# The first stage of a fused transformer kernel: TensorE's wait for the weights moved behind the transpose, with 18 and 3 keep-warm matmuls in place of 22 and 7

### Which function is being tuned?

```python
# layer "sa0": 16 heads of 8 features, causal
h = _ln(x, ln1_g, ln1_b)
q = (h @ sa_wq + sa_bq).reshape(Bx, Lx, H, HD) * scale
k = (h @ sa_wk + sa_bk).reshape(Bx, Lx, H, HD)
v = (h @ sa_wv + sa_bv).reshape(Bx, Lx, H, HD)
q = _apply_rope(q, cos[:Lx], sin[:Lx])
k = _apply_rope(k, cos[:Lx], sin[:Lx])
a = _attn(q, k, v, causal=True).reshape(Bx, Lx, E)
x = x + (a @ sa_wo + sa_bo)
```

### Which lines change?

In the first layer (`n == 0`) TensorE's wait for the first weights moves from ahead of `turn` to behind it. The number of keep-warm matmuls in `turn` goes from 22 to 18, and behind the transpose from 7 to 3. The other layers stay as they are.

```diff
 WARM = {
-    "sa0": dict(turn=22, h=7, q=7, o0=6),
+    "sa0": dict(turn=18, h=3, q=7, o0=6),
...
                 start_projection(name, "q", ps_q)
-                pe.wait_ge(w_loaded[name], 16)
+                if n > 0:
+                    pe.wait_ge(w_loaded[name], 16)
                 if n > 0 and not b.get("topk"):
                     residual(n)
                 turn(n)
+                if n == 0:
+                    pe.wait_ge(w_loaded[name], 16)
                 keep_warm(name, "h", spare)
                 pe.wait_ge(h_ready, n + 1)
```

### Where does the old version spend its time?

The page is one execution under the profiler, slowest core; times in us unless marked ns, Lnnn a source line. Parts: engine busy times, 40 slices in busy tenths (PEclk is TensorE's granted clock), DMA queues, the critical chain, the costliest instruction groups (busy, mean ns, idle before and its releaser), DMA issues.

```text
span 103.2 us, 2445 instructions; the slowest of 8 cores (101.4 to 103.2 us)
## 1 busy us (share of the span) xinstructions
PE 90.6 (88%) x996; PEld 67.7 (66%) x996; DVE 48.6 (47%) x164; ACT 43.8 (42%) x130; POOL 9.7 (9%) x20
## 2 busy tenths in 40 slices
PE   0089998999699988999999997799979999999990
PEld 0066875776367575566875784477547769999990
DVE  0300669844678223664059655755365526312211
ACT  1400034320177569284726201443237337876650
POOL 7400050420020101000000120002000200000000
PEclk9999999999999999999999999999999999988888
DMA  3899999999810000000000000000000000000000
GB/s 55 153 226 208 252 410 336 299 299 349 321 57 0 0 3 6 0 0 0 6 0 0 0 6 0 0 0 0 6 0 0 6 3 0 0 0 0 6 0 25
DMA packets 2891, 7.83 MB, mean 76 GB/s; under 512 B 576, under 2 KB 1600, under 8 KB 2624
## 3 DMA queue, kind: packets, MB, share of 16 engines
q1 hardware_dynamic: 2448, 7.50, 25.0%
q10 hardware_dynamic: 432, 0.17, 0.7%
HBM read 7.60 MB, written 0.07 MB: 74 GB/s over the span
## 4 chain that ended last, share of the span: by engine, by line
PE 66%; issue 12%; DVE 12%; DMA 4%; ACT 1%; POOLq 1%; POOL 1%; SPq 0%; DVEq 0%
PE ps_s L666 9%; PE ps_s L888 8%; PE ps_s L820 7%; PE ps_s L834 6%; PE ps_q L666 5%; DMA w_sb<-in_weights 4%; PE ps_k L905 4%; PE ps_q L905 4%; DVE row_max L540 4%; PE ps_s L798 4%; PE ps_y L845 2%; PE ps_y L678 2%; PE ps_s L866 2%; DVE feat_self L495 2%; PE ps_q L713 2%
## 5 line engine op out<-in xcount | busy, mean ns | idle before, releaser
L666 PE MATMUL ps_s<-zeros 128*32 128x256 bf16 x108 | 17.3, 300 | 5.6 <-DMA w_sb<-in_weights 5.6
L666 PEld LDWEIGHTS ps_s<-zeros 128*32 128x32 bf16 x108 | 9.8, 105 | 9.8 <-issue 5.7
L453 ACT ACTIVATE hid_e<-ps_s,cols_sb 128x128 f32<-128x128 f32 x32 | 11.4, 368 | 7.6 <-PE ps_s L888 6.4
L395 ACT ACTIVATE shifted<-ps_s,row_max 128x64 f32<-128x64 f32 x24 | 5.6, 315 | 18.3 <-DVE row_max L540 18.3
L888 PE MATMUL ps_s<-feat_self,moe_sb 128*128 128x128 f32 x64 | 12.9, 293 | 0.1
L540 DVE TENSOR_REDUCE row_max<-ps_s 128x4 f32<-128x256 f32 x24 | 9.0, 417 | 4.7 <-PE ps_s L798 4.7
L820 PE MATMUL ps_s<-ident,shifted 128*128 128x128 f32 x48 | 9.2, 295 | 2.1 <-DVE shifted L546 1.6
L888 PEld LDWEIGHTS ps_s<-feat_self,moe_sb 128*128 128x128 f32 x64 | 10.3, 207 | 0.4 <-DVE feat_self L495 0.4
L403 ACT ACTIVATE probs_t<-ps_s 128x256 f32<-128x256 f32 x24 | 8.6, 385 | 2.5 <-PE ps_s L820 2.4
L552 DVE RECIPROCAL rden<-ps_s 128x64 f32<-128x64 f32 x12 | 6.7, 558 | 4.6 <-PE ps_s L834 4.3
L363 ACT ACT_TABLE_LOAD x6 | 7.7, 1283 | 2.2 <-issue 2.1
(11 more groups left out here) (139 smaller groups left out, 134.1 us busy)
## 6 DMA issues: line engine op xcount, KB each, us to landing
moe_sb<-in_moe_w SPq DMA_DIRECT2D x2, 2048.0 KB, 18.3
w_sb<-in_weights SPq DMA_DIRECT2D x5, 256.0 KB, 9.6
mlp_sb<-in_mlp_w SPq DMA_DIRECT2D x2, 512.0 KB, 9.7
w_sb<-in_weights SPq DMA_DIRECT2D x1, 384.0 KB, 6.2
w_sb<-in_weights SPq DMA_DIRECT2D x1, 128.0 KB, 4.9
tables_sb<-in_tables SPq DMA_DIRECT2D x1, 120.0 KB, 5.4
tables_sb<-in_tables SPq DMA_DIRECT2D x1, 99.0 KB, 5.0
ident<-in_identity ACTq DMA_DIRECT2D x1, 64.0 KB, 2.5
```

The lines of the kernel that those rows point to most:

```text
L453: nc.scalar.activation(hid_e[:, e % 2, c, :], ps_s[:, c, 0:P], ACT.Gelu, bias=col("moe", f"f{e}_{c}")).then_inc(expert_active, 1)
L666: mm(bank[0:BLOCK_F, 0:WARM_N], zeros16[:, :].broadcast_to([P, BLOCK_F]), zeros16[:, :].broadcast_to([P, WARM_N]), start=True, stop=True)
```

### What were the times without the change?

| what | value |
|---|---|
| time, median of 3 runs | 104.27 us (103.46 to 104.4) |
| the profiled execution | 104.96 us, span 103.2 us on its slowest core |
| spans of the 8 cores in it | 103.0, 102.7, 103.2, 103.1, 101.5, 101.5, 101.8, 101.4 us |
| mean granted TensorE clock, cores 0 to 3 and 4 to 7 | 0.977 and 0.998 or more |
| TensorE busy | 90.6 us (88% of the span) |
| VectorE, ScalarE, GpSimd busy | 48.6, 43.8, 9.7 us |

### What was predicted before the run?

The prediction took TensorE's own queue ahead of the first projection as the bound; starting the key projection at 6.35 instead of 11.17 us gave 104.27 - 4.8 = 99.5 us. It predicted 99.7 us, range 98.8 to 101.9 us.

### Faster or slower?

The edit saved 3.7% of the run time.

| | before | after |
|---|---|---|
| time, median of 4 runs each | 103.97 us (103.46 to 104.4) | 100.35 us (100.31 to 100.48) |
| spans of the 8 cores, profiled execution | 101.4 to 103.2 us | 96.4 to 98.5 us |

The ratio is 0.963, with a 95% interval of 0.959 to 0.966: 3.6 us less (the 104.27 us of the kernel before that the forecast starts from is the median of the first three of its four runs). It was forecast as 99.7 us, range 98.8 to 101.9 us.

The account below looks back on a forecast made before the run.

Parts of the forecast that it names:

- What bounds the stage: Ahead of the first projection: TensorE's own queue binds, idle until 5.60 us for weights, then 22 keep-warm matmuls (4.50 us).
- The start of the key projection: First layer: key projection can start at about 6.35 us, after cols_sb and the feat_self copy, against 11.17 us before.
- The pause for the weights: Ahead of the first projection: TensorE stops at about 5.1 us for the weights, right where the clock's rise is due.
- Slack of the later loads: Behind the first projection: later loads have slack, so the 4.8 us gain should reach the end.
- The gain of the whole program: Whole kernel: the key projection's 4.8 us earlier start reaches the end, 104.27 - 4.8 = 99.5 us.
- the clock's rise: First stage: TensorE became fast only about 4 us after its first matmul; the rise might slip a few microseconds.
- The cost of a late rise: Projections, residual and mask matmuls (3.8 us at the fast clock) stretch, losing about 2 us of gain: 101.5 us.
- The way to slower: Slow clock through the whole first stage doubles roughly 8 us of matmuls: 107.5 us; chance 0.02 of slower by over 1%.

### Why was the prediction right in direction and size, and where it was not?

**What bounds the stage: right.** It was said that ahead of the first projection TensorE is bound by its own queue, 22 and 7 matmuls of zeros that begin only when the weights land, while xhat has long been ready. This is the main cause of the gain. With the wait for the weights moved behind the transpose and the 22 and 7 left as they were, the kernel took 99.57 us against 104.63 us before (ratio 0.953), and the key projection began at 6.7 to 7.4 us in place of about 11 us. Nothing behind the first scores took it back: from the first score matmul to the end a core took 86.5 to 86.7 us, in the kernel before (its four cores at the full granted clock) as in every changed one.

**The start of the key projection: right within 0.2 us.** It was put at 6.35 us, set by the load of gain and bias (cols_sb), and 4.8 us earlier than before. On core 2 of the changed kernel it was at 6.16 us, 5.0 us earlier, but not by that path: cols_sb was there in time, and what its path waited for was the transpose. It had been put at 4.85 us and ran at 5.15 us, as xhat was done at 5.00 us and not at 4.79 us, and took 0.44 us at the slow pace. That the two came out within 0.2 us is in part luck. On four of the eight cores cols_sb did end last. Seven cores started the key projection at 6.00 to 6.50 us, core 0 at 7.05 us, since there weights and cols_sb came later.

**The pause for the weights: half right.** It was said that TensorE stops at about 5.1 us for the weights. Two cores stopped for them behind the transpose (0.46 and 0.99 us); five stopped ahead of it, for xhat (0.20 to 0.58 us).

**Slack of the later loads: not on every core.** It was said that they come early enough. The second load of the first layer's weights, which the residual's matmuls need, held core 2 up by 0.3 us. When the changed kernel was run again, on another chip, it held three cores up by 0.7 to 1.0 us: they took 4.6 to 5.0 us from the start of the key projection to the first scores, where 3.8 us is the usual figure. None of them was the slowest core, so the time doesn't show it.

**The gain of the whole program, 104.27 - 4.8 = 99.5 us: too large.** Measured were 3.6 us (103.97 to 100.35), still inside the stated range of 98.8 to 101.9 us. The gain of the usual core was taken for that of the time, which goes by the slowest of eight. The step that failed is the clock's rise. It was read off one core of before, as about 4 us after the first matmul, and treated as a date that holds for all: either it slips or it doesn't. In truth it differs from core to core. The trace of before had that already: the 22 zeros took from 4.03 us (core 4) to 4.85 us (core 3), which by the pitches of the last section is a rise 3.0 to 4.7 us after the first matmul. And with the changed kernel's 18 matmuls of zeros (0.89 to 4.91 us at the slow pace) some core had no fast clock for its projections: two and three cores in the two traced executions, one to three by the spans in the six others. Such a core then runs its projections and part of the residual at half pace, until 9 to 10 us, and ends about 1.6 us behind the rest (98.5 against 96.9 us). On core 6 nearly all of this is the clock; on core 0 it is 1.1 us, and late weights are the rest. With 22 in place of 18 and all else as in the changed kernel, no core missed it, and the time was 99.43 us against 100.6 us of the changed kernel on the same chip. So the change is two effects: the move gives 5.1 us, and the fewer zeros ahead of the transpose take 1.2 us back (measured on two chips; on that of the 1.2 us the changed kernel gained 3.8 us).

**The cost of a late rise: about 2 us foreseen, about 1.6 us measured on a core and 1.2 us of the time, but in the wrong branch.** A late rise was held for the less likely case, with 101.5 us for the whole kernel. It happened on one to three of eight cores in each of eight executions, which is enough for the time and makes it the usual case.

**The way to slower, the slow clock through the whole first stage (107.5 us): not seen.** Even with only 6 zeros ahead of the transpose, where all cores were late, the clock rose within the first stage (at about 9.6 us on core 0, 11.3 us on core 7), and the kernel was still faster than before (101.84 against 104.63 us).

**The counts by themselves** were not told apart from the move in the sum. With the old place of the wait, 18 and 3 gave 103.63 us against 104.63 us. That is not a gain that adds to the move's: with the wait moved, TensorE runs most of its zeros in time that the data need anyway. The 7 or 3 behind the transpose make no difference that is clear of noise: with 22 ahead, the ratios are 0.953 (0.949 to 0.957) and 0.952 (0.949 to 0.954), each against the kernel before on its own chip.

The Trainium skill, "TensorE: Matmul & The Clock Gate", section "Part 1: The HAM clock gate", says that the hardware watches TensorE's activity in a rhythm that is "free-running — it doesn't reset when your kernel starts". The traces agree as far as they go: with 22 and 3 zeros TensorE began at 0.89 us on all eight cores, and yet the clock came up near 3.6 us on core 2 and after 5.7 us on core 3. They show the spread, not the rhythm behind it.

**What stays open.** In the traces with the wait moved, TensorE had stopped ahead of the rise on all 14 cores that ran the whole key projection at the slow pace, and wherever it had not stopped, the clock was up by 6.9 us at the latest. But a pause ahead of the rise does not always cost. Of the cores that had run all 18 zeros at the slow pace and then waited, seven waited 0.20 to 0.71 us and were fast by the key projection; six waited 0.23 to 0.99 us and stayed slow. The length of the pause alone doesn't sort them. What is shown is that less activity ahead of the first projection makes more cores late (all eight with 6 zeros, one to three with 18, none with 22), not by which rule. With 22 ahead, none of 16 traced cores paused before its clock was up or ran the key projection slowly, and all spans of eight executions were at most 98.1 us; that a late rise can't happen there is not shown. That xhat comes late is a second source of pauses: filling only the stretch behind the transpose left a late core in three of four executions. Why the kernel with 6 zeros took 0.5 to 1.0 us more than its spans and the usual 1.8 us explain is open too.

### What carries over to other kernels?

Move a wait behind all work that doesn't need it, filler included: an in-order engine makes everything behind the wait late. Size the filler for the latest core, not for the mean. A piece too much costs only its length, 0.11 us at the fast pace and 0.21 us at the slow one here, and nothing where the data aren't there yet; four pieces too few left one to three cores slow for several microseconds and cost 1.2 us, as the slowest core is the time. When a stage starts earlier, look for the next load that it now has to wait for. When an 8-core program gains less than its typical core, look at the spans of all cores in every execution, and compare the duration of one fixed group of matmuls on a late core and on a usual one.

### What did the runs show of the hardware?

**The rise differs by several microseconds between cores that start together.** The pitch (from one start to the next) is 0.213 us at the slow pace (18 in 4.02 us) and 0.111 us at the fast one (7 in 0.95 us), the last one's duration (0.40 and 0.28 us) taken off. From it the point of the rise can be worked out. These are cores 2 and 3 of the kernel with 22 and 3 zeros:

```profile
0.89 3.90 PE L666 MATMUL ps_s<-zeros 128*32 128x256 bf16 x22 [0.89 <-POOL zeros L318]
```

```profile
0.89 4.88 PE L666 MATMUL ps_s<-zeros 128*32 128x256 bf16 x22 [0.89 <-POOL zeros L318]
```

In the first, 3.90 - 0.28 = 3.62 us are 21 pitches, about 13 slow and 8 fast, so the clock rose near 3.6 us. In the second all 22 were slow. The latest rise without a pause ahead of it came with the move alone, within the 7 zeros behind the transpose, near 6.9 us (core 5, 7 in 1.32 us). 256 columns in 0.213 us are 1.2 GHz, the lower of TensorE's two levels; the fast pitch is near what 2.4 GHz gives (0.107 us).

**The granted clock of the profile does not show it.** The windows of core 6 of the changed kernel (us, TensorE busy, granted clock, DMA share, GB/s), whose 6.0 to 8.3 us were all at half pace and whose 10.3 to 12.0 us were at the full one:

```profile
6.00:8.30 2.30, 2.30 (x11) 1.00 0.96 267
...
10.30:12.00 1.70, 1.70 (x14) 1.00 1.09 288
```

Both say 1.00, and the mean of the core is 1.000. A slow start has to be read from the durations: 1.22 us against 0.71 for the same four matmuls.
